# Cross-attention with a gated feed-forward step in fp32: the tail keys' values projected in three chunks of 128 rows, weights of the feed-forward loaded in halves, gate products moved

**Trace summary.** The page is one execution under the profiler, slowest core; times in us unless marked ns, Lnnn a source line. Parts: engine busy times, 40 slices in busy tenths (PEclk is TensorE's granted clock), DMA queues, the critical chain, the costliest instruction groups (busy, mean ns, idle before and its releaser), DMA issues.

```text
span 420.4 us, 7962 instructions
## 1 busy us (share of the span) xinstructions
PE 369.8 (88%) x3026; PEld 283.9 (68%) x3026; DVE 268.4 (64%) x519; ACT 170.6 (41%) x364; POOL 112.4 (27%) x112
## 2 busy tenths in 40 slices
PE   1979999999999999999999998799879999975451
PEld 0667867699779789779789877699835455453230
DVE  1475999706998255999253999922665265137996
ACT  1264646432544432354331355541122212129892
POOL 1101445311443020434020343710010000006874
PEclk9989999999999999999999999999999999995555
DMA  6964004000010000002000002007790000100333
GB/s 223 321 153 103 0 12 162 1 2 2 2 39 32 2 2 0 0 0 70 0 0 0 2 2 101 0 2 298 271 418 24 2 0 2 41 0 19 100 87 108
DMA packets 6562, 27.36 MB, mean 65 GB/s; under 512 B 1158, under 2 KB 1286, under 8 KB 5246
## 3 DMA queue, kind: packets, MB, share of 16 engines
q1 hardware_dynamic: 6526, 26.90, 18.7%
HBM read 23.58 MB, written 3.28 MB: 64 GB/s over the span
## 4 chain that ended last, share of the span: by engine, by line
PE 63%; DVE 23%; ACT 6%; issue 6%; ACTq 0%; POOL 0%; DMA 0%; DVEq 0%; POOLq 0%
PE ps_mm L456 39%; PE ps_heads L852 3%; PE ps_heads L828 3%; PE ps_heads L588 3%; DVE probs_t L1391 3%; PE ps_mm L800 3%; DVE probs_t L1381 3%; ACT c_arena L1226 3%; DVE kv_arena L1383 2%; ACT kv_arena L1235 2%; PE ps_pv L602 2%; DVE normed L1285 2%; PE ps_heads L574 2%; DVE normed L1436 1%; DVE probs_t L1396 1%
## 5 line engine op out<-in xcount | busy, mean ns | idle before, releaser
L1794 POOL TENSOR_TENSOR kv_arena<-kv_arena,probs_t 100x720 f32<-100x720 f32 x32 | 45.2, 1414 | 89.9 <-DVE probs_t L1396 88.7
L1010 ACT ACTIVATE kv_arena<-kv_arena 100x720 f32<-100x720 f32 x32 | 25.6, 801 | 64.3 <-DVE kv_arena L1383 64.3
L456 PE MATMUL ps_mm<-c_arena,wkv_arena 128*128 128x360 f32 x128 | 42.3, 472 | 0.0
L1762 POOL TENSOR_TENSOR ctx_l<-c_arena,ctx_h 128x360 fp32r<-128x360 f32 x16 | 14.2, 895 | 75.4 <-ACT ctx_h L988 75.4
L456 PEld LDWEIGHTS ps_mm<-c_arena,wkv_arena 128*128 128x128 f32 x128 | 23.5, 192 | 11.5 <-issue 0.9
L951 ACT ACTIVATE t_arena<-ps_mm,half_gate_b 128x400 f32<-128x400 f32 x16 | 9.5, 593 | 52.3 <-PE ps_mm L456 29.7
L1381 DVE TENSOR_REDUCE probs_t<-ps_heads 100x8 f32<-100x720 f32 x32 | 28.8, 902 | 2.9 <-PE ps_heads L574 2.7
L1019 ACT ACTIVATE kv_arena<-ps_heads 90x800 f32<-90x800 f32 x32 | 26.6, 833 | 8.9 <-PE ps_heads L588 8.8
L1404 DVE SCALAR_TENSOR_TENSOR t_arena<-t_arena,ps_mm 128x400 f32<-128x400 f32 x16 | 9.1, 569 | 32.3 <-PE ps_mm L456 32.3
L1383 DVE TENSOR_TENSOR kv_arena<-ps_heads,probs_t 100x720 f32<-100x720 f32 x32 | 29.0, 907 | 1.1
L588 PE MATMUL ps_heads<-ident,kv_arena 100*90 100x100 f32 x256 | 27.7, 251 | 2.1 <-DVE kv_arena L1383 2.1
(11 more groups left out here) (192 smaller groups left out, 892.9 us busy)
## 6 DMA issues: line engine op xcount, KB each, us to landing
w_arena<-in_d SPq DMA_DIRECT2D x1, 4096.0 KB, 13.3
kv_arena<-in_d SPq DMA_DIRECT2D x1, 4096.0 KB, 15.0
out<-kv_arena SPq DMA_DIRECT2D x16, 200.0 KB
c_arena<-in_ctx_tail SPq DMA_DIRECT2D x4, 720.0 KB, 6.0
x<-in_x SPq DMA_DIRECT2D x1, 2400.0 KB
wkv_arena<-in_wk SPq DMA_DIRECT2D x1, 1024.0 KB, 5.3
a_arena<-in_wq SPq DMA_DIRECT2D x1, 1024.0 KB, 10.5
stage<-in_wv SPq DMA_DIRECT2D x1, 1024.0 KB, 10.3
```

The source lines that it names most:

```text
L456: mm = pe.matmul(bank[0:rows, 0:cols], lhs, rhs, start=(n == 0), stop=(n == len(mats) - 1))
L1010: act.activation(w, w, ACT.Exp, scale=SCALE).then_inc(raised, 1)
L1762: pool.tensor_tensor(ctx_l[c % 2][:, :, 0:rows], raw, ctx_h[c % 2][:, :, 0:rows].bitcast(F32), ALU.subtract).then_inc(ctx_low_made, 1)
L1794: pool.tensor_tensor(w, w, inv, ALU.mult).then_inc(divided, 1)
```

**Timings so far.**

- median of 3 runs: 421.91 us (421.12 to 422.31)
- profiled execution: 422.25 us, span 420.4 us
- mean granted TensorE clock: 0.941
- busy: PE 369.8 us (88%), DVE 268.4 (64%), ACT 170.6 (41%), POOL 112.4 (27%)
- chain that ended last: PE 63%, DVE 23%, ACT 6%, issue 6%

**Task.**

```python
x = x + attn(layernorm(x), ctx, mask)      # rmsnorm; q, k, v; softmax(q k / sqrt(32), masked)
                                            # out = (probs v) @ wo.T;  sigmoid(xn @ wg.T) * out
x_norm = layer_norm(x, in_gamma, in_beta)
thought = x_norm[:, -1, :] @ agg_w + agg_b  # one row for each batch
for _ in range(4):
    t = layer_norm(thought, pn_gamma, pn_beta)
    t = gelu(t @ d1_w + d1_b)               # 512 -> 2048
    thought = thought + (t @ d2_w + d2_b)   # 2048 -> 512
broadcast = (thought @ bc_w + bc_b)[:, None, :]
gate = sigmoid(x_norm_without_affine @ gate_w + gate_b)   # for all 16 x 100 rows
x = x + layer_norm(out, out_gamma, out_beta)  # out = x_norm + gate * broadcast
```

**Change tried.**

- Values: a group's 4 x 90 context rows are gathered into three chunks of 128, 128 and 128 rows (the third with a gap's worth of repeated rows), so that 3 x 12 matmuls take the place of 4 x 12; ScalarE then copies the values out in seven pieces. Splitting a chunk into high and low parts takes one to three instructions each.
- Loads: d1 and d2 are loaded in halves, the first half of each earlier; agg is loaded earlier.
- Order: two warm-up matmuls fewer (`HEAT`); in the opening the K products 2 and 3 come later and each batch gets its own variance and `rstd`; in group 0 the next group's K products move into the softmax; ScalarE splits wo behind the K products; in the last group the gate products move behind the output projection.
- `normalise2` is a `scalar_tensor_tensor` in the place of a `tensor_scalar`.
- The gate products of group 3 (48): before, 17 behind the third thought step, 13 in the waits of the fourth, 18 behind it and ahead of the transposes for `broadcast`; now 12, 13 and 23, the last 23 as 4, 3, 5 and 11 between the small matmuls of `broadcast`. The last two tanh of group 3 stand in ScalarE's output stage, and `raise_gates(3)` stands behind the outputs of group 0.

```diff
 FS = F // P
 STEPS = 4
 TAIL = M // 4
+EARLY = 64
+LATE = TAIL - EARLY
 HEAD_ROWS = M - TAIL
 SCALE = float(HD) ** -0.5
 EPS_LN, EPS_IN = 1e-5, 1e-6
...
-HEAT = 8
+HEAT = 6
 
 
...
 
     def batch(self, lot, u):
...
+                raw = ctx_t[:, 0:KD * M].rearrange("p (k n) -> p k n", k=KD)
+                return [(split[:, :, 0:rows], raw[:, :, first:first + rows])]
+            raw = ctx_t[:, 0:KD * TKEYS].rearrange("p (k n) -> p k n", k=KD)
+            if c == 0:
+                return [(split[:, :, 0:96], raw[:, :, 0:96]), (split[:, :, 96:P], raw[:, :, TAIL + EARLY:TAIL + 96])]
+            if c == 1:
+                return [(split[:, :, :].rearrange("p k (b n) -> p k b n", b=2),
+                         raw[:, :, TAIL:3 * TAIL].rearrange("p k (b n) -> p k b n", b=2)[:, :, :, 0:EARLY])]
+            return [(split[:, :, 0:EARLY].rearrange("p k (b n) -> p k b n", b=2)[:, :, :, LATE:32],
+                     raw[:, :, 0:2 * (32 - LATE)].rearrange("p k (b n) -> p k b n", b=2)),
+                    (split[:, :, 0:EARLY].rearrange("p k (b n) -> p k b n", b=2)[:, :, :, 0:LATE],
+                     raw[:, :, 2 * TAIL:4 * TAIL].rearrange("p k (b n) -> p k b n", b=2)[:, :, :, EARLY:TAIL]),
+                    (split[:, :, EARLY:P], raw[:, :, 3 * TAIL:3 * TAIL + EARLY])]
+
+        VALUE_ROWS = [[(0, 0, 0, TAIL), (96, 1, EARLY, LATE)],
+                      [(0, 1, 0, EARLY), (64, 2, 0, EARLY)],
+                      [(0, 2, EARLY, LATE), (32, 3, EARLY, LATE), (64, 3, 0, EARLY)]]
+        VALUE_COPIES = 7
+        COPIED = [2, 4, 7]
+        COMPLETE = [1, 3, 5, 7]
 
         def x2_parts(s):
...
 
+
+                sp.wait_ge(done["g"], KD * NG)
+                load_part("d1", d1, 2, 4)
+                sp.wait_ge(mix_kept, full.group_units * NG if geo.full else B)
+                load_part("d2", d2, 0, FS // 2)
+
             branch(sp, lambda: attend(tail), lambda: attend(full))
 
-            sp.wait_ge(done["g"], KD * NG)
-            sp.wait_ge(done["fg"], KD)
...
+            sp.wait_ge(done["o"], KD * NG)
+            load_w("agg", agg)
             sp.wait_ge(x1_ready, B)
             sp.dma_start(last_row, x[L - 1:L, :, :]).then_inc(last_row_loaded, 16)
 
-            load_w("agg", agg)
-            load_w("d2", d2)
+            sp.wait_ge(done["fg"], KD)
+            load_part("d1", d1, 0, 2)
+            load_part("d2", d2, FS // 2, FS)
...
+                bank_use.clear()
                 pe.wait_ge(heat_made, 1)
                 for _ in range(HEAT):
                     pe.matmul(ps_s[:, 0, :], heat[:, 0:P], heat[:, :], start=True, stop=True)
-                for m in range(3):
-                    project_k(tail, 0, m)
+                project_k(tail, 0, 0, bank=0)
+                project_k(tail, 0, 1, bank=1)
                 turn_x(0, 0, open_bank[0])
                 turn_x(0, 1, open_bank[1])
-                project_k(tail, 0, 3)
+                project_k(tail, 0, 2, bank=0)
                 turn_x(0, 2, open_bank[2])
...
-                        project_v(tail, g, 2 * b - 1, 8)
-                        mix_batch(g, b - 1)
+                        batch_scores(g, 2)
+                        project_v(tail, g, 2, bank=0)
...
+                    batch_scores(g, 2)
+                    project_v(tail, g, 2, bank=0)
+                    turn_back(g - 1, 2)
+                    turn_half(g, 1, 0)
+                    project_g(g, 0, 0, 8, bank=1)
+                    turn_half(g, 1, 1)
+                    turn_back(g - 1, 3)
+                    project_g(g, 0, 8, bank=1)
+                    mix_batch(g, 1)
                     batch_scores(g, 3)
-                    if is_first(g):
-                        project_g(g, 2)
-                        turn_half(g, 2, 0)
-                        project_g(g, 3, 0, 8)
-                        turn_half(g, 2, 1)
-                        project_g(g, 3, 8)
+                    project_g(g, 1, bank=0)
+                    turn_half(g, 2, 0)
+                    project_g(g, 2, bank=1)
+                    turn_half(g, 2, 1)
+                    if not last:
+                        project_g(g, 3, bank=0)
...
-                            turn_x2(0, 0)
-                        project_g(g, 1)
-                        turn_half(g, 2, 1)
-                        if last:
...
-                    n = g + 1
-                    if not last:
-
-                        project_k(tail, n, 0)
+                        project_k(tail, n, 0, bank=1)
                         turn_half(g, 3, 0)
...
+                        project_k(tail, n, 3, 0, 2, bank=1)
                         turn_x(n, 3, ps_tr)
-                        project_k(tail, n, 3, 2)
+                        project_k(tail, n, 3, 2, bank=1)
                         for m in range(KD):
-                            project_q(n, m)
-                    else:
-
-                        turn_half(g, 3, 0)
-                        gate(0, 0)
-                        turn_x2(1, 0)
-                        gate(0, 1)
-                        turn_half(g, 3, 1)
-                        turn_x2(1, 1)
-                        gate(0, 2)
-                        mix_batch(g, 3)
-                        turn_x2(1, 2)
-                        gate(0, 3)
-                        turn_x2(1, 3)
-                        pe.wait_ge(mix_kept, GB * g + GB)
-                        for m in range(KD):
-                            project_o(g, m)
-                        for b, bank in enumerate((ps_tr, ps_pt[:, 0, :], ps_pt[:, 1, :], ps_s[:, 0, :])):
-                            turn_back(g, b, bank)
+                            project_q(n, m, m % 2)
+                        return
+                    pe.wait_ge(x1_ready, GB * g)
+                    turn_x2(0, 0)
+                    project_g(g, 3, 0, 4, bank=0)
+                    mix_batch(g, 2)
+                    turn_x2(0, 1)
+                    project_g(g, 3, 4, 9, bank=0)
+                    turn_x2(0, 2)
+                    turn_half(g, 3, 0)
+                    turn_half(g, 3, 1)
+                    project_g(g, 3, 9, bank=0)
+                    turn_x2(0, 3)
+                    mix_batch(g, 3)
+                    gate(0, 0, 0, 6)
+                    turn_x2(1, 0)
+                    gate(0, 0, 6)
+                    pe.wait_ge(mix_kept, GB * g + GB)
+                    for m in range(KD):
+                        project_o(g, m, (m + 1) % 2)
+                        if m < GB - 1:
+                            turn_x2(1, m + 1)
+                    gate(0, 1, 0, 4)
+                    for b, bank in enumerate((ps_pv, ps_pt[:, 0, :], ps_pt[:, 1, :], ps_s[:, 0, :])):
+                        turn_back(g, b, bank)
+                    gate(0, 1, 4)
+                    gate(0, 2)
+                    gate(0, 3)
...
 
             parts_of_gate = 3 * KD
...
-                    gate_products(n, 26, 4)
+                    gate_products(n, later[n] + 9, 4)
                 add_parts(s + 1)
                 if half == 0:
-                    gate_products(n, 0, 17)
-                else:
-                    gate_products(n, 30, 18)
-
-
...
-            for m in range(KD - 1):
-                gate(1, m)
+            gate(1, 0)
...
             turn_thought(0)
+            gate(1, 2, 0, 4)
             pe.wait_ge(w_loaded["agg"], 16)
             pe.wait_ge(row_loaded, 16 * 2)
...
             for s in range(STEPS):
                 think(s)
 
+            gate_products(3, 25, 4)
             pe.wait_ge(th_kept, STEPS + 1)
             for k in range(KD):
...
             t.then_inc(tht_done, 1)
+            gate_products(3, 29, 3)
             pe.wait_ge(w_loaded["bc"], 16)
             pe.wait_ge(tht_ready, STEPS + 2)
 
@@ -893,17 +957,22 @@
                 mm = pe.matmul(ps_s[32 * k:32 * k + 32, 0, :], th_t[:, k, :], bc[:, k, :], start=True, stop=True)
             mm.then_inc(up_done, 1)
 
+            gate_products(3, 32, 5)
             pe.wait_ge(up_kept, 2 * STEPS + 1)
             for m in range(KD):
                 mm = pe.matmul(ps_pv[:, m * B:(m + 1) * B], hid[:, m * P:(m + 1) * P], pick[:, :], start=True,
                                stop=True)
             mm.then_inc(bc_done, 1)
+            gate_products(3, 37, parts_of_gate * KD - 37)
 
             def back(g, s):
 
                 i = GB * g + s
                 pe.wait_ge(lifted, i + 1)
-                if not is_first(g):
+                if is_first(g):
+                    if s >= 2:
+                        pe.wait_ge(kept["fg"], KD * NG + s - 3)
+                else:
                     pe.wait_ge(out_ready, i - GB + 1)
                 for k in range(KD):
...
                 act.wait_ge(done["v"], geo.v_tiles * i + c + 1)
-                act.activation(dst, bank[0:rows, :], ACT.Copy).then_inc(kept["v"], 1)
+                if geo.full:
+                    rows = geo.chunks[c][1]
```

(170 more changed lines are left out.)

337 lines of the change are left out of this document (168 added, 169 removed).

**Forecast.** Groups bound by TensorE, except VectorE's softmax chain in group 0 and the first two thirds of group 3. Savings 5.5 + 6 + 4.5 + 1.5 + 1 + 2 = 20.5 us, 20 kept for new waits: 402 us, range 396 to 409.

**Effect.** New time over old: 0.9721, so faster.

The changed kernel takes 409.51 us (median of 4 runs, 409.27 to 411.32) where the kernel before, run beside it, took 421.65 us (421.12 to 422.31): a ratio of 0.9721, interval 0.9689 to 0.9752. It is faster by about 12 us, and 7.5 us slower than the 402 us forecast. The profiled execution, 411.32 us, is the slowest of the four; it has a span of 409.5 us.

A forecast was written before the change was run, and what follows sets the result against it.

The forecast's parts named there:

- the value products: In each group, 12 fewer value products at 0.23 us each: 2.8 us a group, 11 us in all.
- groups 1 and 2: The two middle groups, bound by TensorE, should give their 5.5 us of value products whole.
- the four thought steps: The stretch of four steps: about 0 forecast; only 5 gate products moved, at 0.19 us each, were counted.
- the opening: Up to the first scores: two warm-up products and one K product leave from ahead of the transposes, 1.5 us saved.
- the gate products: Filling waits before the first thought step saves 1 us; those behind the fourth step and the 5 moved, net 2 us.
- Group 0: Two normalisations of 6.91 us at its end shrink, about 5 us off a VectorE path; 6 us counted, values included.
- Group 3: A 3.77 us normalisation and a 3.66 us projection at a dropped clock should not wait: 4.5 us with the values.
- The risk that the forecast named: Halved loads collide or come late, group 3's order leaves TensorE waiting at lowered clock: 23 us, 425 us; slower 0.02.
- Behind the steps: After the fourth step: 4.4 us of gate products leave the path, about 2.5 given back, net 2 us saved.

**Why the prediction was wrong: work moved into the serial steps was left out of the sum.**

**The main cause of the gain is the value products, as forecast; they were sized a little too high.** The change gathers a group's 4 x 90 value rows into three chunks of 128, and leaves 48 of 192 matmuls out. The forecast took 0.23 us each, the step from one product to the next, 11 us in all. The changed kernel with the 12 products of each third chunk made twice took 418.4 us in place of 409.5: the 48 products are worth 8.9 us of the 12.1 us gained. The assumption that a product over 128 rows takes as long as one over 90 held: in the changed kernel the 24 products of two chunks take 5.79 us where 12 before took 2.93 in the chain. In groups 1 and 2, where the rest of the 11 us can be followed, it went into new waits: TensorE's busy time fell by 2.6 us a group and the group by 1.9, and the idle time in a group rose from 0.06 us to 0.7 us. With the products made twice it was 0.2 us. It is a wait for ScalarE's copies of the transposed probabilities, on an engine that now makes more copies and splits (27.7 us busy in the group in place of 25.6). This is the wait in group 1 of the changed kernel (waited in all, times, longest):

```profile
PE ps_pv L635 <- ACT kv_arena L1093: 0.7, 2, 0.5
```

**The step that failed: the four thought steps counted as unchanged.** The forecast added up the groups, the opening and the gate products and gave the steps no term but the five products that leave one of them; this is a term put at nothing without a reason. The change also moves the row statistics of three of group 3's four batches from ahead of the first thought step into the first and second step, and GpSimd's `rstd` (one over the standard deviation) of the batches from behind the second to behind the third thought `rstd`; the diff above leaves these lines out. The steps are one serial chain through VectorE and GpSimd, and what is put in their streams ahead of the next thought row lengthens it: 0.9 us in the first step (one batch), 3.6 us in the second (two batches, the 1.90 us of GpSimd, and a normalisation that waits for it; 3.1 us where the clock was still up to the step's end, in the profile with the value products made twice), and, in the profiled execution, 2.1 us in the third, whose d1 products began at a granted clock of 0.50 after TensorE had been idle for 3.07 us. Together 6.6 us. With the statistics alone put back where they stood, the kernel took 404.47 us, 5.0 us less than the changed one, and the stretch ahead of the steps grew by 0.7 us: there VectorE's work lies beside TensorE's gate products. These 5.0 us are the larger part of the 7.5 us by which the forecast of 402 us was too low; with them it would have been 407. The rest is a balance: in the profiled executions group 0, groups 1 and 2 and the end gave 6.9 us less than forecast, the opening and group 3 gave 3.8 us more.

**Group 0: a wait of VectorE taken for one of the group.** Two normalisations that took 6.91 us while GpSimd divided and split wo were counted as 5 us off the path, 6 with the values; the group gave 2.3 us. The normalisations did shrink, to 2.06 us. But TensorE had K products to do beside them, and the kernel before waited only 1.04 us for all of it (its waits in this group: waited in all, times, longest):

```profile
PE ps_tr L471 <- DVE x_l L1293: 1.0, 1, 1.0
```

The group had 2.4 us of TensorE's idle time in all (59.42 less 57.05), and with the clock at 1.00 that was about the most that a repair of VectorE's chain could give; the changed kernel has 2.8 us of it, in other places. TensorE's busy time fell by 2.75 us, as much as the 12 value products take, so the group's gain of 2.3 us is no more than theirs. The chain that ended last had named VectorE for most of the group's first 40 us, and the forecast read that as slack in TensorE.

**Group 3: more than forecast, and in part for another reason.** The forecast expected a normalisation of 3.77 us to go away because its new form, a `scalar_tensor_tensor`, would not wait for GpSimd. With the old form put back the kernel took the same 409.51 us, and both forms waited (2.26 and 1.99 us) until GpSimd had finished dividing. This fits the Trainium skill, SBUF — State Buffer, section Who interferes with whom: a VectorE instruction with two inputs in SBUF contends with a GpSimd instruction that reads SBUF, as a `tensor_scalar` in its two-port mode does. That section has the later of the two blocked until the first is finished; here the wait of the kernel before was longer than one instruction, from 264.59 us through the rest of a division and two splits of GpSimd that ended at 268.16 us. What shortened the wait was not isolated; in the changed kernel GpSimd makes its two divisions in one run there and the splits behind them.

What did help is read from the traces alone. In the stretch from group 3's scores to the first step TensorE's busy time fell by 3.9 us: 2.8 of them are the value products, and most of the rest is the clock, which the forecast had named. In the kernel before it had fallen to 0.50 behind a wait of 2.2 us for the second layernorm's rows (0.83 over 270 to 280 us), and the 12 products behind that wait took 3.66 us where later ones take 2.2; in the changed kernel it stayed at 1.00. TensorE's idle time fell from 7.1 to 3.6 us. The wait of 2.2 us for those rows became several of at most 1.0 us, 2.3 in all, so nothing was gained there but the clock; the 2.5 us of waits around the first thought row are gone, and in the trace gate products stand in their place. These parts were not taken apart further. The waits in this stretch, before and then after:

```profile
PE ps_tr L627 <- DVE x2a_l L1444: 2.2, 1, 2.2
...
PE ps_heads L877 <- DVE c_arena L1640: 0.9, 1, 0.9
PE ps_heads L808 <- issue: 0.8, 1, 0.8
PE ps_pv L814 <- DVE c_arena L1632: 0.8, 1, 0.8
```

```profile
PE ps_tr L660 <- DVE x2a_l L1560: 1.3, 2, 0.7
PE ps_mm L487 <- DVE x2a_l L1560: 1.0, 1, 1.0
```

The risk that the forecast named, halved loads that come late or collide with the last row's, did not come true: VectorE waits 3.7 us for the last row in the changed kernel, and TensorE waits for no load there.

**The opening: right in direction, and more than twice as large.** The stretch to the first scores, with two warm-up products and one K product fewer ahead of the first transposes and a variance for each batch, is 3.5 us shorter where 1.5 were forecast. TensorE's wait of 2.8 us for VectorE ahead of the first Q product is gone. No run took this apart, and in five profiles with the same opening its end lies between 33.7 and 34.3 us.

**Behind the steps: half right.** Of 48 gate products of group 3, 18 stood behind the fourth step, ahead of the products for the broadcast. The time from the end of that step to the first transpose of the output stage fell from 9.09 to 6.98 us. But the two tanh moved into ScalarE's output stage (0.95 us) and the additions moved into VectorE's (1.20 us, with GpSimd's addition beside them stretched from 1.27 to 2.82 us) gave 1.6 us of it back. The five products taken from the third step saved nothing: behind it VectorE's and GpSimd's chain to the next thought row is as long as the 17 products were, and the step takes 15.7 us with 12 of them and 15.8 with 17. With all of this undone the kernel took 410.58 us, 1.1 us more, in runs that overlap with the changed kernel's: the part is worth about 1 us or less, where 2 were forecast.

**What to carry to other kernels.**

When a change touches every engine's stream, read the diff stream by stream and ask of each line moved whether it now stands inside a serial chain; a row statistic of 0.7 us is free beside TensorE's products and costs its full length between two steps that wait for each other. The gain from relieving another engine is bounded by the idle time of the engine that paces the stage (2.4 us in group 0), and by what a lowered clock costs behind a wait (1.4 us in group 3), so take these from the busy times of each stage before taking any saving from the chain. Work removed from the pacing engine was worth 80% of its length here (8.9 of 11 us), as waits for the next engine came up.

**What the runs showed of the hardware.**

- TensorE was idle for 3.06 or 3.07 us in the second thought step of three profiles; in all three the granted clock fell to the lower level behind it, and the 32 d1 products took 5.71, 5.34 and 4.87 us in place of 3.64. In a fourth profile, with an idle time of 2.85 us, it stayed at 1.00 and they took 3.64 us. Whether the length of the wait decides this is not shown.
- GpSimd's power over 100 x 4 elements took 1.00 us with the statistics at their old place, and 1.90 us when it started 0.17 us behind four VectorE `tensor_scalar` of 1.20 us in all.
- A `scalar_tensor_tensor` over 100 x 512 with its factor broadcast from one column took 0.74 us, the `tensor_scalar` 0.54 us. Started during two divisions of GpSimd they took 2.26 and 1.99 us and ended 0.6 and 0.3 us behind them.
